# A range check's or-passes move from the end phases of a graph kernel to its load

## What was changed

The 15 passes of 2048 words are replaced by 63 passes of 512 words, one for each stored chunk but the first two, which share one. In the load, the pass over chunk n-1 stands on VectorE behind the cast of chunk n and behind whatever of statistics, normalization or split that position has. The accumulator moves from a stage slot to `hidden`. Mask and reduction (now on 512 words) follow right behind the last group's split; the reduced column goes into `bound` and is turned, reduced and compared together with the third pass's scale. The flag's own matmul and the work at tiles 6 to 29 of the third pass are gone.

```diff
@@ -48,17 +48,13 @@
 ACT_TILES = 2
 EPS = 1e-5
 ONE_BITS = 0x38383838
-PIECE = TILES * GW // 8
-PIECES = 2 * GROUPS - 1
+CHUNK_WORDS = GT * GW // 4
 
 C_STATS, C_STD, C_NORM, C_TURN, C_COPY, C_SMALL, C_SPLIT, C_SELF, C_COPY_RT = 0, 1, 1, 2, 3, 4, 5, 6, 7
 
 HELD_CHUNKS = {1: {6: 1}, 2: {0: 1, 3: 1, 6: 2}, 3: {0: 2, 3: 1, 6: 1, 7: 1}, 4: {0: 2, 3: 1, 6: 1, 7: 1},
                5: {0: 2, 3: 1, 6: 1, 7: 1}, 6: {0: 2, 3: 1, 6: 1, 7: 1}, 7: {0: 2, 3: 1, 6: 1}}
 LAST = GROUPS - 1
-LOOKS_BEFORE = {0: 1, 4: 5, 5: 4}
-LOOKS_IN_PASS3 = {6, 9, 12, 15, 18}
-MASK_AT, REDUCE_AT, FLAG_TURN_AT, FLAG_AT = 21, 24, 28, 29
 SPLIT_EXP = 14
 EXP_MASK = 0x7F800000
 EXP_ONE = 1 << 23
@@ -142,7 +137,7 @@
         g1parts = stage[:].rearrange("p s c -> p (s c)").bitcast(F16)[:, 0:TILES * 2 * D].rearrange(
             "p (t d) -> p t d", t=TILES)
 
-        seen = stage[:, SLOTS - 1, :].bitcast(U32)
+        seen = hidden[:].bitcast(U32)
         words = a8[:].rearrange("p g t i -> p (g t i)").bitcast(U32)
 
         x_in = [sem(f"x_in{q}") for q in range(4)]
@@ -373,7 +367,9 @@
                 act.wait_ge(h1_summed, g + 1)
                 if g == 0:
                     act.wait_ge(rt_done, GROUPS)
-                elif g > 1:
+                elif g == 1:
+                    act.wait_ge(odd_ready, 1)
+                else:
                     act.wait_ge(g1u_done, g - 1)
                 nc.scalar.activation(hidden_t[g % 2], rows[:, g * GT:(g + 1) * GT, :].rearrange("p t d -> p (t d)"),
                                      ACT.Relu).then_inc(h1_ready, 1)
@@ -549,7 +545,8 @@
                         small_products1(g - 1)
                     if g == LAST and jg == 3:
                         pe.wait_ge(g1_copied, LAST)
-                        turn_peaks((2,), 2)
+                        pe.wait_ge(odd_ready, 1)
+                        turn_peaks((2, 4), 2)
                     if g == LAST and jg == 4:
                         pe.wait_ge(u_copied, LAST)
                         spread_peaks(1, 2)
@@ -580,9 +577,6 @@
                 pass3_part(t, rest, 1).then_inc(pass3_done, 1)
             for t in range(4, TILES):
                 pe.wait_ge(pass3_read, t - 3)
-                if t == FLAG_TURN_AT:
-                    pe.wait_ge(odd_ready, 1)
-                    pe.matmul(ps[0:1, MA, 0:P], odd[:], ident[:], start=True, stop=True).then_inc(odd_turned, 1)
                 pass3_part(t, most, 0)
                 pass3_part(t, rest, 1).then_inc(pass3_done, 1)
 
@@ -620,10 +614,11 @@
                 ins.then_inc(dve_chain, 1)
                 dve.wait_ge(dve_chain, steps[0])
 
-            def make_scales(first, count, n):
+            def make_scales(first, count, n, extra=0):
 
                 dve.wait_ge(peaks_turned, n)
-                nc.vector.tensor_reduce(brow[0:1, 0:count], ps[0:1, MA, 0:count * P].rearrange("p (k i) -> p k i", k=count),
+                taken = count + extra
+                nc.vector.tensor_reduce(brow[0:1, 0:taken], ps[0:1, MA, 0:taken * P].rearrange("p (k i) -> p k i", k=taken),
                                         AX.X, ALU.max).then_inc(row_ready, 1)
                 dve.wait_ge(spread, n)
                 cols = slice(first, first + count)
@@ -634,19 +629,14 @@
                 return nc.vector.tensor_scalar(scale[:, cols].bitcast(I32), expo[:, cols], -1.0,
                                                float((2 * 127 + SPLIT_EXP) * EXP_ONE), ALU.mult, ALU.add)
 
-            looks = [0]
-
-            def look():
-
-                k = looks[0]
-                looks[0] += 1
-                if k == 0:
-                    dve.wait_ge(cast_act, NCHUNK)
-                    dve.wait_ge(cast_dve, NCHUNK)
-                else:
-                    dve.wait_ge(looked, k)
-                so_far = seen if k else words[:, 0:PIECE]
-                nc.vector.tensor_tensor(seen, so_far, words[:, (k + 1) * PIECE:(k + 2) * PIECE], ALU.bitwise_or
+            def look(n):
+
+                dve.wait_ge(cast_act, n + 1)
+                dve.wait_ge(cast_dve, n + 1)
+                if n > 1:
+                    dve.wait_ge(looked, n - 1)
+                so_far = seen if n > 1 else words[:, 0:CHUNK_WORDS]
+                nc.vector.tensor_tensor(seen, so_far, words[:, n * CHUNK_WORDS:(n + 1) * CHUNK_WORDS], ALU.bitwise_or
                                         ).then_inc(looked, 1)
 
             def cast(n):
@@ -728,9 +718,16 @@
                         normalize(s - 1)
                     if s and c == C_SPLIT:
                         split_g0_lo(s - 1)
+                    if n > 1:
+                        look(n - 1)
             norm_stats(GROUPS - 1)
             normalize(GROUPS - 1)
             split_g0_lo(GROUPS - 1)
+            look(NCHUNK - 1)
+            dve.wait_ge(looked, NCHUNK - 1)
+            nc.vector.tensor_scalar(seen, seen, ONE_BITS, ONE_BITS, ALU.bitwise_or, ALU.bitwise_xor).then_inc(looked, 1)
+            dve.wait_ge(looked, NCHUNK)
+            nc.vector.tensor_reduce(bound[:, 4:5], seen, AX.X, ALU.max).then_inc(odd_ready, 1)
 
             def sum_h1(g):
 
@@ -759,15 +756,14 @@
 
             sum_h1(0)
             for g in range(LAST):
-                for _ in range(LOOKS_BEFORE.get(g, 0)):
-                    look()
                 if g + 1 < LAST:
                     sum_h1(g + 1)
                 copy_u(g)
                 ins = peak_g1(g, peaks[:, g:g + 1])
             link(ins)
             nc.vector.tensor_reduce(bound[:, 2:3], peaks[:, 0:LAST], AX.X, ALU.max).then_inc(peaks_ready, 1)
-            make_scales(2, 1, 2).then_inc(scale_ready, 1)
+            make_scales(2, 1, 2, extra=1).then_inc(scale_ready, 1)
+            nc.vector.tensor_scalar(general[:], brow[0:1, 1:2], 0.0, None, ALU.is_gt).then_inc(general_known, 1)
 
             dve.wait_ge(cast_act, NCHUNK)
             for g in range(LAST):
@@ -788,20 +784,6 @@
                 done_a = done_b = 0
                 r, bank, m = rows[:, t % TILES, :], P3_BANKS[t % 4], mv[:, t % 2, :]
                 last, u = t - 1, (t - 1) % 2
-                if t in LOOKS_IN_PASS3:
-                    look()
-                if t == MASK_AT:
-                    dve.wait_ge(looked, PIECES)
-                    nc.vector.tensor_scalar(seen, seen, ONE_BITS, ONE_BITS, ALU.bitwise_or, ALU.bitwise_xor
-                                            ).then_inc(looked, 1)
-                if t == REDUCE_AT:
-                    dve.wait_ge(looked, PIECES + 1)
-                    nc.vector.tensor_reduce(odd[:], seen, AX.X, ALU.max).then_inc(odd_ready, 1)
-                if t == FLAG_AT:
-                    dve.wait_ge(odd_turned, 1)
-                    nc.vector.tensor_reduce(brow[0:1, 1:2], ps[0:1, MA, 0:P], AX.X, ALU.max).then_inc(row_ready, 1)
-                    dve.wait_ge(row_ready, 4)
-                    nc.vector.tensor_scalar(general[:], brow[0:1, 1:2], 0.0, None, ALU.is_gt).then_inc(general_known, 1)
                 for step in range(7):
                     if t < TILES:
                         if done_a:
```

More of the change, by code:

```diff
@@ L126, in graph_layers @@
         rstd = sb("rstd", [P, GT], F32)
-        odd = sb("odd", [P, 1], F32)
         general = sb("general", [1, 1], I32)
@@ L166, in graph_layers @@
         odd_ready = sem("odd_ready")
-        odd_turned = sem("odd_turned")
         pass1_done = sem("pass1_done")
```

## The program it belongs to

```python
# x: 4096 x 128 f32; adj: 4096 x 4096 int32; four weights of 128 x 128 f32
a = adj.astype(f32)
x = layernorm(x + (x + a @ x))                 # first product with adj
h = relu(x @ ws0.T + (a @ x) @ wn0.T)          # second
h = relu(h @ ws1.T + (a @ h) @ wn1.T)          # third
out = layernorm(x + h)
```

## Where the time went without the edit

| what | value |
|---|---|
| time | 408.66 us median; the profiled execution 409.87 us |
| span in the profile | 408.1 us |
| TensorE matmuls busy | 375.8 us (92%), 20.0 of every 20 us from 100 to 200 us |
| VectorE busy | 237.3 us (58%); 8.63 of 20 us at 180 to 200, 18.92 of 20 at 320 to 340 |
| ScalarE busy | 114.6 us (28%) |
| chain that ended last | PE 79%, DMA 9%, DVE 7%, ACT 2% |
| VectorE idle ahead of its chunk casts | 61.3 us, ended by the transfers |
| TensorE's waits after the load | 0.6 us on L505 for ScalarE's copy, 0.3 us on L562 for VectorE |
| last matmul group; last VectorE work | ends 400.74 us; ends 405.05 us |

### Its profile

The page is one execution under the profiler, slowest core; times in us unless marked ns, Lnnn a source line. Parts: engine busy times, 40 slices in busy tenths (PEclk is TensorE's granted clock), DMA queues, the critical chain, the costliest instruction groups (busy, mean ns, idle before and its releaser), DMA issues.

```text
span 408.1 us, 7144 instructions
## 1 busy us (share of the span) xinstructions
PE 375.8 (92%) x2816; PEld 279.6 (69%) x2816; DVE 237.3 (58%) x683; ACT 114.6 (28%) x165; POOL 0.9 (0%) x8
## 2 busy tenths in 40 slices
PE   0496899999999999999999999999999999999992
PEld 0284667667587776867854764554888888888882
DVE  3755445262442625336242588834369999999985
ACT  1763345344344354253311311014110000001000
POOL 0000000000000000000000000000000000000000
PEclk9998999999999999999999999999999999999998
DMA  9999998999899897997500000000330000100010
GB/s 252 399 413 360 349 389 343 413 328 373 317 364 414 328 391 302 373 382 307 221 26 0 2 2 0 0 2 0 104 104 27 2 28 26 29 2 27 27 34 22
DMA packets 23536, 76.28 MB, mean 187 GB/s; under 512 B 1488, under 2 KB 14288, under 8 KB 15312
## 3 DMA queue, kind: packets, MB, share of 16 engines
q1 hardware_dynamic: 19280, 73.73, 47.7%
q10 hardware_dynamic: 4224, 2.10, 1.7%
HBM read 71.63 MB, written 4.19 MB: 186 GB/s over the span
## 4 chain that ended last, share of the span: by engine, by line
PE 79%; DMA 9%; DVE 7%; ACT 2%; SPq 2%; issue 1%; DVEq 0%
PE ps L562 27%; PE ps L488 24%; PE ps L452 20%; DMA stage<-in_adj_t 9%; PE ps L505 4%; PE ps L479 2%; PE ps L472 1%; ACT a L313 1%; DVE rows L691 1%; DVE a L655 1%; DVE stats L667 1%; SPq L237 1%; DVE rows L663 1%; PE ps L463 1%; DVE rows L664 1%
## 5 line engine op out<-in xcount | busy, mean ns | idle before, releaser
L452 PE MATMUL ps<-xparts,a 128*128 128x256 f16 x1024 | 122.1, 277 | 11.4 <-ACT a L313 4.5
L452 PEld LDWEIGHTS ps<-xparts,a 128*128 128x128 fp8e4 x1024 | 100.4, 99 | 34.2 <-ACT a L313 9.6
L488 PE MATMUL ps<-a,gparts 128*128 128x512 fp8e4 x512 | 116.4, 379 | 0.0
L562 PE MATMUL ps<-stage,a 128*128 128x256 f16 x1024 | 112.8, 273 | 0.3 <-DVE rows L815 0.3
L562 PEld LDWEIGHTS ps<-stage,a 128*128 128x128 fp8e4 x1024 | 99.8, 98 | 12.8 <-DVE rows L815 0.6
L488 PEld LDWEIGHTS ps<-a,gparts 128*128 128x128 f16 x512 | 49.8, 98 | 55.7 <-issue 3.1
L313 ACT ACTIVATE a<-stage 128x1024 fp8e4<-128x1024 int32 x64 | 67.0, 1053 | 47.8 <-DMA stage<-in_adj_t 47.8
L655 DVE CAST a<-stage 128x1024 fp8e4<-128x1024 int32 x64 | 43.6, 688 | 61.7 <-DMA stage<-in_adj_t 61.3
L815 DVE SCALAR_TENSOR_TENSOR rows<-ps,inv,rows 128x128 f32<-128x128 f32 x128 | 44.5, 348 | 4.1 <-PE ps L562 4.0
L407 ACT ACTIVATE std<-mv,cols 128x1 f32<-128x1 f32 x32 | 9.4, 294 | 95.8 <-DVE mv L828 95.8
L649 DVE TENSOR_TENSOR stage<-stage,a 128x2048 uint32<-128x2048 uint32 x14 | 32.1, 2291 | 0.2
(11 more groups left out here) (65 smaller groups left out, 193.6 us busy)
## 6 DMA issues: line engine op xcount, KB each, us to landing
stage<-in_adj_t SPq DMA_DIRECT2D x64, 1024.0 KB, 6.9
rows<-in_x SPq DMA_DIRECT2D x4, 512.0 KB, 5.6
x_dram<-rows ACTq DMA_DIRECT2D x8, 256.0 KB, 9.6
out<-rows SPq DMA_DIRECT2D x7, 256.0 KB, 2.3
out<-rows SPq DMA_DIRECT2D x4, 64.0 KB, 1.9
w1t_sb<-in_w_t SPq DMA_DIRECT2D x1, 128.0 KB, 9.8
turned<-in_wn SPq DMA_DIRECT2D x1, 64.0 KB, 5.7
wn0t_sb<-in_wn_t SPq DMA_DIRECT2D x1, 64.0 KB, 10.2
```

Of the source, the lines that this page charges most:

```text
L452: mm = pe.matmul(sums1[:, t, :], a8[:, s, j, t * P:(t + 1) * P], xparts[:, j, :], start=(j == 0 and t % 2 == 0), stop=(j == TILES - 1), sk ...
L488: mm = pe.matmul(ps[:, acc_bank(g), :], gparts[:, j, part * D:(part + 1) * D], a8[:, g, j, :], start=(first and j == jg * GT and part == 0 ...
L562: mm = pe.matmul(ps[:, P3_BANKS[t % 4], part * 2 * D:(part + 1) * 2 * D], a8[:, t // GT, j, (t % GT) * P:(t % GT + 1) * P], g1parts[:, j, ...
```

## Expected

It took VectorE's string in the load as the added cost, with TensorE busy nearly without a gap from about 92 us: 3.9 + 1.2 - 1.0 - 0.7 = 3.4 us slower, 412.1 us, range 409.2 to 414.3.

## Measured

Change in run time: +1.3%.

The kernel after takes 413.15 us (median of 4 runs, 412.70 to 414.63) against 408.40 us before (4 runs, 407.86 to 409.12): ratio 1.0127, 95% interval 1.0097 to 1.0156 (the quotient of the two medians is 1.0116). It is slower by about 4.75 us. The profiled execution took 414.63 us; its span is 412.8 us against 408.1.

What follows compares the result with a forecast made beforehand.

Steps and rivals of the forecast that it cites:

- Most passes fit into VectorE's idle time between chunks: Load: most of the 63 short passes, about 0.65 us each, fall into VectorE's idle time; those of chunks 0 and 1 do not.
- 1.3 us per group in groups 1 to 3: Load, groups 1 to 3: two passes lengthen VectorE's string before a stage slot frees; 3 x 1.3 = 3.9 us slower.
- about 1 us of it covered by queued transfers: Load: 1 us taken off for queued transfers covering some of the 3.9 us and for TensorE's delay loosening the loop, together.
- 0.3 us per group in groups 4 to 7: Load, groups 4 to 7: slack of 1.0 us before TensorE wants chunk 2 leaves about 0.3 us each, 1.2 us slower.
- 0.7 us back in the end phases: Second and third pass: removing or-passes gives back only TensorE's waits, 0.6 and 0.3 us by the table; gain put at 0.7.
- 2.9 up to the fourth statistics: Load, groups 1 to 3: the 3.9 us cost, with the 1.0 us deduction for queued transfers and a loosened loop taken off.
- nothing at the end: After the last tile: VectorE has caught up before it, so the tail stays as it was.

## Looking back

### Why the prediction was right

The forecast was slower, 412.1 us with a range to 414.3; measured was 413.15 us.

**The main cause is the one forecast.** The or-passes at the first two chunk positions of a group stand in VectorE's back-to-back string of statistics, cast, normalization and cast, and TensorE, or the next transfer into a stage slot, waits for the last cast of that string. The string got 1.20 us longer: in group 4 it took 5.88 us from the first statistics instruction to the end of the cast of chunk 2 before, and 7.08 after. With only these 14 passes left in the load the kernel took 412.52 us; with none 408.10 us; with all passes kept and these two per group moved two chunks later (and the next two of each group one) 407.68 us; with these two made twice 425.22 us. So where these 14 stand costs over 4 us, and that there are 63 of them costs nothing measurable.

**Most passes fit into VectorE's idle time between chunks: right.** What VectorE waits for transfers ahead of its casts fell from 61.3 to 28.9 us, and the kernel that makes every pass, but not in that string, is no slower than the one that makes none in the load.

**1.3 us per group in groups 1 to 3, because the string frees a stage slot and the next chunk's transfer holds TensorE, about 1 us of it covered by queued transfers: right in size, the path right in part.** From the second statistics to the fourth, which covers groups 2 and 3, the profile went from 49.05 to 50.54 us: 1.49 us. It is not even: group 2 went from 24.98 to 25.27 us, group 3 from 24.07 to 25.27. The chain of waits shows why (start us, us, what; behind the string of group 2 and of group 3, first before and then after):

```profile
65.91 7.99 DMA stage<-in_adj_t
...
90.81 1.91 PE ps L452 x16
```

```profile
69.28 1.91 PE ps L448 x16
...
94.55 1.91 PE ps L448 x16
```

Only group 2 went through a transfer before. In group 3 TensorE waited for the cast of chunk 2 itself, with no slack, and there the 1.20 us count in full. After the change it waits for that cast in both. Which path a group takes is not fixed: with no passes in the load it was group 2 that went straight to TensorE and group 3 that went through a transfer.

In group 1 the chain goes through a transfer before and after. The time from the first statistics to the second grew by 3.58 us, from 22.34 to 25.92: the string up to the transfer is 1.21 us longer (6.11 to 7.32), the transfer took 7.75 us and not 7.06, and a stretch in which TensorE's granted clock stood at half fell before this time in one execution and inside it in the other. There 16 matmuls of the first pass and 8 of the second took 3.10 and 2.21 us, against 1.92 and 1.73 at the same place before: 1.66 us. These are one execution each, and the kernel with only the 14 passes needed 22.60 us there, so what the two passes cost in group 1 stays open.

**0.3 us per group in groups 4 to 7, since TensorE needs chunk 2 only about 1.0 us after its cast is done: a little small.** The groups followed each other at 24.79 to 24.80 us before and at 25.27 us after: 0.47 us each. From the fourth statistics to the eighth it is 97.47 and 99.37 us, 1.9 us in place of 1.2. The slack was sized right (TensorE got chunk 2 0.31 us late); what I left out is that the first 16 matmuls after the wait take 1.91 us, where 16 in an unbroken run take 1.75.

**0.7 us back in the end phases, where I took TensorE's waits for a backlog of VectorE that the or-passes make: too large, the wrong cause.** It is 0.2 us (194.41 to 194.22 us from the last statistics to the last matmul). The waits that I had counted as VectorE's backlog are still there after the change, 0.6 us for ScalarE's copy and 0.3 us for VectorE's first sum of the third pass, so the or-passes had no part in them. The change took 15.4 us of or-passes, mask, reductions and comparison out of VectorE's third pass and got nothing for it, because TensorE set the pace there: VectorE's wait for it grew from 4.0 to 18.0 us instead.

**The sum by the two profiles, and some luck in it.** The spans differ by 4.7 us: 2.25 us up to the second statistics (the half-clock stretches included), 1.49 to the fourth, 1.90 to the eighth, -0.19 to the last matmul, and -0.75 from there to the end (7.36 us before, 6.61 after). The forecast had 2.9 up to the fourth statistics, 1.2, -0.7 and nothing at the end. So groups 4 to 7 and the end phases together were 1.2 us too low. The load up to the fourth statistics was 0.8 us too low as well, and that happens to be made up by the end, in which nothing was changed.

**What stays open.** The kernel with the two passes per group made later was even faster than the kernel before beside which it ran, 407.68 against 409.01 us, ratio 0.9959 (0.9924 to 0.9994). Its profile is 0.2 us shorter from the eighth statistics to the last matmul; the 0.5 us from the second to the eighth are within what two executions of the same load differ by, and the rest was not traced to a cause. Whether the 48 passes at the other positions of the load cost anything beside the 14 is not settled: with them the kernel took 413.15 us and without them 412.52, but the two times come from two sets of runs, and by the ratios to before (1.0127 and 1.0080, with intervals that overlap) they would cost 1.9 us and not 0.6.

### What to carry to other kernels

An engine's idle time can be filled for nothing, but not at every point of its program: before putting work into a load loop, find the places where the engine runs back to back and something else waits for the end of that run, and put the work behind it. Here a shift by one or two chunk positions made the difference of 5 us between 412.5 to 413.2 and 407.7 us. And work taken off an engine that only follows another one is worth what the other waited for that work, read wait by wait; a wait that the step has without that work stays.

### What the runs showed that I had not expected

A pass that follows its own predecessor directly, and waits for its result on a semaphore, costs more than one with another instruction between. In the timeline of VectorE in the kernel that makes the passes of the first two positions twice (start us, us, instruction), the next cast starts 1.40 and 1.42 us after a pair of passes, while it starts 0.60 us after a single one:

```profile
117.56 1.49 DVE L643 TENSOR_TENSOR hidden<-hidden,a 128x512 uint32<-128x512 uint32 x2
118.96 0.69 DVE L649 CAST a<-stage 128x1024 fp8e4<-128x1024 int32 x1
...
121.47 1.51 DVE L643 TENSOR_TENSOR hidden<-hidden,a 128x512 uint32<-128x512 uint32 x2
122.89 0.69 DVE L649 CAST a<-stage 128x1024 fp8e4<-128x1024 int32 x1
123.50 0.68 DVE L643 TENSOR_TENSOR hidden<-hidden,a 128x512 uint32<-128x512 uint32 x1
124.10 0.69 DVE L649 CAST a<-stage 128x1024 fp8e4<-128x1024 int32 x1
```

The Trainium skill, page "VectorE: DVE Perf Modes", section "The DRAIN you can't avoid", says of eight copies in a row that a semaphore after each of them costs nothing extra. These rows differ: a pass that waits for the one directly before it adds 0.80 to 0.82 us, one that waits for an older pass 0.60 us.

The stretch at half the clock came early in the load, but not at the same place in each execution. The view by stretches, of the kernel before and then of the kernel after (window us: length, then busy us of PE, PEld, DVE, ACT and POOL with counts, granted clock, DMA share, GB/s):

```profile
32.00:34.00 2.00, 0.11 (x1) 0.11 (x2) 0.69 (x1) 1.06 (x1) 0.00 (x0) 0.99 0.97 410
34.00:36.00 2.00, 2.00 (x11) 1.41 (x10) 0.69 (x1) 0.90 (x1) 0.00 (x0) 0.50 0.93 377
```

```profile
50.00:52.00 2.00, 0.41 (x4) 0.22 (x2) 0.69 (x1) 0.77 (x1) 0.00 (x0) 1.00 0.95 376
52.00:54.00 2.00, 1.65 (x11) 1.27 (x12) 1.10 (x2) 0.98 (x3) 0.00 (x0) 0.72 1.02 421
54.00:56.00 2.00, 2.00 (x9) 1.15 (x8) 1.45 (x3) 0.94 (x1) 0.00 (x0) 0.50 1.09 391
```

Both times TensorE had been nearly idle just before, while a chunk was transferred (0.11 and 0.41 of 2 us busy), and the clock then stood at half, 1.2 of 2.4 GHz. Such a stretch is worth 1.6 us in the kernel before (16 matmuls in 3.56 us, against 1.93 in the kernel after at the same place) and 1.7 us in the kernel after, more than the change costs in a group. The kernel with no passes in the load shows none between 26 and 64 us, and the one that makes the two passes twice has one more in group 6, behind a wait of 2.0 us for VectorE's cast; after the same string in the next group it has none (16 matmuls in 1.91 us). So one trace's landmarks should not be compared with another's without the clock beside them.

The end after the last matmul took 7.36 us before and 6.6 to 6.9 us in the five other kernels. The difference lies behind VectorE's last instruction: up to its end it is 4.31 us before and 4.30 after, and from there to the end of the span 3.05 and 2.31. Nothing in the change was expected to touch this, it is one execution of before, and no run was made to tell a cause.
